# Two-layer adaLN kernel: modulation, weight splits, gates and down-weight scaling at other places of the first attention

## The diff under test

The modulation matmuls go from the second tile into the first, and the values' projection (V) from the first into the second. The first score task gets four filler matmuls of 512 columns ahead of it. GpSimd's first weight remainder waits for the first tile's maxima. The gates, the gated output weights and the biased residual go from GpSimd, spread over the third and fourth tile, to VectorE in one block behind the last tile's maxima. The gated down weights go from the fourth tile to GpSimd's work among the experts, in two halves of four experts, and TensorE's first down matmul waits for the first half only.

```diff
             if kind == "S":
-                sh["clock"].keep(pe, pv, att.keep["S"][k[0]])
+                first = att.causal and k == (0, 0, 0)
+                sh["clock"].keep(pe, pv, 4 * BANK if first else att.keep["S"][k[0]])
...
         def finish(e):
-            if e == 0:
-                pe.wait_ge(w["w3_scaled"], 6)
+            if e % EH == 0:
+                pe.wait_ge(w["w3_scaled"], 3 if e == 0 else 6)
...
         pool.wait_ge(sem["y_low_ready"], 1)
+        pool.wait_ge(self.w["mods_ready"], 2)
         nc.gpsimd.tensor_tensor(self.gh[:, :, :], self.h[:, :, :], spread(mods[:, 2, :]), ALU.mult)\
...
     between = {
-        (0, 2): [("Q", 1)], (0, 4): [("K", 1)], (0, 9): [("V", 0)],
-        (1, 3): [("MOD", 0)], (1, 4): [("MOD", 1)], (1, 9): [("MOD", 2)], (1, 10): [("MOD", 3)],
-        (3, 0): [("WO", 0)], (3, 11): [("W3", 2, 1)]}
+        (0, 1): [("MOD", 0)], (0, 2): [("Q", 1)], (0, 3): [("MOD", 1)], (0, 4): [("K", 1)],
+        (0, 6): [("MOD", 2)], (0, 9): [("MOD", 3)], (1, 3): [("V", 0)]}
     for n in range(4):
         between.setdefault((0, 5 + n), []).append(("KE", 1, n))
-    for e, n in enumerate((5, 9, 10, 11)):
-        between.setdefault((0, n), []).extend([("HIGH", e), ("LOW", e)])
-    for n in range(6):
-        between.setdefault((2, 2 * n), []).append(("GATES", n))
-    for n in range(5):
-        between.setdefault((3, 2 + 2 * n), []).append(("W3", n // 2, n % 2))
+    for e in range(EH):
+        between.setdefault((0, 9 + e) if e < 3 else (1, 0), []).append(("HIGH", e))
+        between.setdefault((1, 0), []).append(("LOW", e))
     a_tasks = L0.tasks(turned + [("MC", 0)] + halves + first(L0), between)
+    at = a_tasks.index(("M", L0.tiles - 1)) + 1
+    a_tasks[at:at] = [("GATES", 0), ("WO", 0)]
...
-                if kind == "GATES":
...
-                if kind == "WO":
...
+                if kind == "LOW":
+                    if k[0] == 0:
+
+                        pool.wait_ge(A.sem["max_ready"], 1)
                     low(pool, *k)
...
-                elif kind == "W3":
...
             moe.gpsimd(pool)
-            for e in range(EH, E):
-                low(pool, e)
+            pool.wait_ge(loaded["w3"], 48)
+            for half in range(2):
+                for k in range(3):
+                    w3 = m["w3"][0:CH[k], k, half * EH:(half + 1) * EH, :]
+                    gate = mods[0:CH[k], 1, 2, :].unsqueeze(1).broadcast_to([CH[k], EH, D])
+                    nc.gpsimd.tensor_tensor(w3, w3, gate, ALU.mult).then_inc(ready["w3"], 1)
+                for e in range(EH + 2 * half, EH + 2 * half + 2):
+                    low(pool, e)
...
+                elif kind == "GATES":
+
+                    for n in range(4):
+                        Slot(slots, "a", "MOD", n).wait_read(dve)
+                    scales, gates, signs = mods[:, :, 1, :], mods[:, :, 2, :], sign[:, :, :]
+                    nc.vector.tensor_scalar(scales, scales, 1.0, None, ALU.add).then_inc(ready["mods"], 1)
+                    gate_steps = Steps(dve, mod_chain)
+                    gate_steps.then(nc.vector.tensor_scalar(signs, gates, 0.0, 2.0, ALU.is_ge, ALU.mult))
...
+                elif kind == "WO":
+
+                    dve.wait_ge(ready["mods"], 2)
+                    dve.wait_ge(loaded["second"], 16 * SECOND)
+                    gate = mods[:, 0, 2, :]
+                    nc.vector.tensor_tensor(a["wo"][:, :], a["wo"][:, :], gate, ALU.mult).then_inc(ready["wo"], 1)
+                    nc.vector.tensor_tensor(a["bo"][:, :], a["bo"][:, :], gate, ALU.mult).then_inc(out_chain, 1)
+                    dve.wait_ge(out_chain, 1)
+                    nc.vector.tensor_tensor(X[:, :, :], X[:, :, :], spread(a["bo"][:, :]), ALU.add)\
+                        .then_inc(ready["x_biased"], 1)
```

More of the change, by code:

```diff
@@ L1301, in adaln_two_layers @@
         m["rstd"] = f["rstd"] = rstd
+        m["mods_ready"] = ready["mods"]
         x_updated = Slot(slots, "a", "P2", 1)
@@ L1377, in _ @@
             rstd.gpsimd(pool, A.rstd[:, :], A.mv[:, :, 1])
-            steps = Steps(pool, mod_chain)
             for kind, *k in a_tasks:
-                if kind == "GATES":
[L1382 to L1397, removed]
-                if kind == "WO":
[L1400 to L1409, removed]
+                if kind == "LOW":
+                    if k[0] == 0:
+                        pool.wait_ge(A.sem["max_ready"], 1)
                     low(pool, *k)
@@ L1477, in _ @@
                     nc.vector.tensor_copy(a["places"][:, :, :, :], places_raw).then_inc(ready["a_places"], 1)
+                elif kind == "GATES":
[5 more added lines that the diff above has]
+                    gate_steps.then(nc.vector.tensor_scalar(signs, gates, 0.0, 2.0, ALU.is_ge, ALU.mult))
+                    gate_steps.then(nc.vector.tensor_scalar(signs, signs, 1.0, None, ALU.subtract))
+                    gate_steps.then(nc.vector.tensor_tensor(gates, gates, signs, ALU.mult))
+                    gate_steps.then(nc.vector.tensor_scalar(gates, gates, 0.25, None, ALU.max))
+                    nc.vector.tensor_tensor(gates, gates, signs, ALU.mult).then_inc(ready["mods"], 1)
+                elif kind == "WO":
[7 more added lines that the diff above has]
+                        .then_inc(ready["x_biased"], 1)
                 else:
```

## The computation

```python
mod = (silu(c) @ wmod).reshape(8, 6, 1, 128)          # one for each layer
sa, ca, ga, sb, cb, gb = mod[:, 0], ..., mod[:, 5]
ga = (2 * (ga >= 0) - 1) * maximum(abs(ga), 0.25)      # gb the same
h = layernorm(x) * (1 + ca) + sa
x = x + ga * attention(h)     # 16 heads of 8, causal, ALiBi; out @ W_out + b_out
h = layernorm(x) * (1 + cb) + sb
x = x + gb * moe(h)           # rmsnorm, top 2 of 8 experts, silu(y W1) * (y W2), then W3; residual h
# second layer: attention of 8 heads, then a feed-forward part with FP4-quantized operands
```

## Where the time went without the edit

| | before |
|---|---|
| runs | 254.05, 254.01, 253.34 us |
| the profiled execution's own time | 252.82 us |
| its span on the slowest core | 250.8 us (all cores: 248.6 to 250.8) |
| TensorE busy | 222.3 us, 89% |
| VectorE busy | 155.5 us, 62% |
| ScalarE busy | 108.2 us, 43% |
| GpSimd busy | 64.1 us, 26% |
| chain that ended last, by engine | TensorE 62%, VectorE 20%, ScalarE 10%, issue 4% |
| mean granted TensorE clock of that core | 0.937 |

### One profiled run, no edit

How to read it: one execution, slowest core, us unless ns; L and a number is a source line. 1 busy time by engine, 2 the same in 40 slices (tenths; PEclk the granted TensorE clock), 3 DMA queues, 4 the chain that set the end, 5 groups by cost and what they waited for, 6 DMA issues and landing times.

```text
span 250.8 us, 3595 instructions; the slowest of 8 cores (248.6 to 250.8 us)
## 1 busy us (share of the span) xinstructions
PE 222.3 (89%) x1178; PEld 140.4 (56%) x1178; DVE 155.5 (62%) x474; ACT 108.2 (43%) x205; POOL 64.1 (26%) x75
## 2 busy tenths in 40 slices
PE   7879398988959788899896999999989999889894
PEld 3537264655643353688685888845545457356363
DVE  1456944667850066395889747583698773526983
ACT  2547248576725431443330433206328750751340
POOL 7102702488962222431292001040000000101000
PEclk9995759999976999999999999999999997997999
DMA  5796050000000007200000000000000000000001
GB/s 125 176 314 168 13 220 1 0 3 0 3 0 3 0 20 200 77 0 3 1 0 0 3 0 0 3 0 1 0 0 4 0 3 0 0 0 3 0 0 42
DMA packets 7071, 8.69 MB, mean 35 GB/s; under 512 B 2399, under 2 KB 5407, under 8 KB 7054
## 3 DMA queue, kind: packets, MB, share of 16 engines
q1 hardware_dynamic: 6334, 7.68, 10.6%
q10 hardware_dynamic: 720, 0.79, 1.3%
HBM read 8.20 MB, written 0.26 MB: 34 GB/s over the span
## 4 chain that ended last, share of the span: by engine, by line
PE 62%; DVE 20%; ACT 10%; issue 4%; DMA 2%; POOL 1%; DVEq 0%; ACTq 0%
PE banks L750 10%; PE banks L487 7%; PE banks L504 7%; PE banks L767 7%; PE banks L469 6%; PE banks L222 6%; PE banks L451 4%; PE banks L520 3%; ACT a_pt L582 2%; PE banks L473 2%; ACT c_pt L582 2%; DMA X<-in_x 2%; PE banks L1564 2%; DVE maxparts L652 1%; DVE maxparts L650 1%
## 5 line engine op out<-in xcount | busy, mean ns | idle before, releaser
L222 PE MATMUL banks<-zeros_bf 128*128 128x512 bf16 x165 | 41.4, 396 | 1.4 <-POOL zeros_bf L1371 1.4
L469 PE MATMUL banks<-head_keys,qs 128*128 128x512 f32 (+2 forms) x96 | 37.5, 435 | 2.3 <-issue 1.2
L637 DVE CUSTOM_DVE_ANT_0 sums<-banks,mask 128x256 bf16<-128x256 f32 (+2 forms) x64 | 28.4, 487 | 16.3 <-PE banks L469 15.9
L487 PE MATMUL banks<-qs,head_keys 128*128 128x512 f32 (+2 forms) x96 | 33.1, 404 | 3.4 <-ACT a_pt L582 1.9
L582 ACT ACTIVATE a_pt<-banks 128x384 f32<-128x384 f32 (+1 forms) x48 | 23.8, 530 | 10.2 <-PE banks L487 9.8
L487 PEld LDWEIGHTS banks<-qs,head_keys 128*128 128x128 f32 x96 | 17.6, 208 | 18.1 <-ACT a_pt L582 8.4
L222 PEld LDWEIGHTS banks<-zeros_bf 128*128 128x128 bf16 x165 | 15.9, 101 | 20.5 <-issue 4.9
L469 PEld LDWEIGHTS banks<-head_keys,qs 128*128 128x128 f32 x96 | 18.5, 207 | 12.3 <-issue 10.2
L767 PE MATMUL banks<-w,moe_hid 128*128 128x128 f32 (+1 forms) x192 | 22.9, 276 | 2.9 <-DVE X L889 2.9
L767 PEld LDWEIGHTS banks<-w,moe_hid 128*128 128x128 f32 (+1 forms) x192 | 22.4, 191 | 4.4 <-issue 3.7
L640 DVE TENSOR_REDUCE c_negmax<-banks 128x1 f32<-128x512 f32 x32 | 20.9, 686 | 5.7 <-PE banks L469 5.6
(11 more groups left out here) (215 smaller groups left out, 343.6 us busy)
## 6 DMA issues: line engine op xcount, KB each, us to landing
w_raw<-in_W1T SPq DMA_DIRECT2D x2, 704.0 KB, 6.7
w_raw<-in_W2T SPq DMA_DIRECT2D x2, 704.0 KB, 9.8
w<-in_W3T SPq DMA_DIRECT2D x2, 512.0 KB, 11.7
wv_wide<-in_Wv SPq DMA_DIRECT2D x1, 512.0 KB, 4.8
bv_wide<-in_bv SPq DMA_DIRECT2D x1, 512.0 KB, 5.7
a_pt<-in_wmod ACTq DMA_DIRECT2D x1, 384.0 KB, 9.9
w<-in_W3T SPq DMA_DIRECT2D x1, 384.0 KB, 13.3
X<-in_x SPq DMA_DIRECT2D x1, 256.0 KB, 4.2
```

Of the source, the lines that this page charges most:

```text
L222: self.nc.tensor.matmul(bank[:, 0:n], self.zeros[:, 0:P], self.zeros[:, 0:n], start=True, stop=True)
L469: last = nc.tensor.matmul(bank[:, c:c + att.keys(q)], qs[:, s, q * P:(q + 1) * P], self.head_keys(h)[:, 0:att.keys(q)], start=True, stop=True)
L487: last = nc.tensor.matmul(bank[:, c:c + S - first], self.head_keys(h)[:, kb * P:(kb + 1) * P], qs[:, s, first:S], start=True, stop=True)
L637: last = nc.vector.tensor_tensor_reduce(sums, bank[:, c:c + keys], sh["mask"][:, S - keys:S], 1.0, LOWEST, ALU.add, ALU.max, top)
```

## Timing with the edit

Run time went down by 3.6%.

The changed kernel takes 243.57 us in the median of six runs (243.27 to 244.93), the kernel before 253.68 us beside it. The ratio is 0.9639, with a 95% interval of 0.9611 to 0.9667: 3.6% faster, 9.2 us of 253.68 (the two medians alone differ by 10.1 us). The ratios in this document leave out executions in which part of the chip ran at a lower clock and took longer than the rest, and the medians keep them.

What follows compares the result with a forecast made beforehand. The prediction took the kernel as bound by TensorE (busy 89% of the span), its clock falling with waits for the row maxima. Sum: 254.0 - 4.5 - 2 - 1 + 0.5 = 247.0 us, range 243.0 to 251.0.

Steps and rivals of the forecast that it cites:

- Maximum parts: Ends of the first attention's tiles: two 16-column VectorE operations, no longer slowed beside GpSimd, give back 4.5 of 4.8 us.
- Clock fillers: First tile, ahead of the first score: no gain counted; named only as lower-clock work that could help delay the scores.
- the way to slower: Modulation matmuls and fillers delay first-tile scores 4 us, scaling stalls routing and first down matmuls 5 us: 256 us; slower 0.07.
- Modulation matmuls into idle time and relief behind: First tile: four matmuls fill idle time; stretch behind: fewer columns and a clock back sooner give 2 us.
- Clock before the last exponentials: Last tile, before its exponentials: the shorter wait may keep the clock above 0.63, worth an estimated 1 us.
- Gates on VectorE: Gates fall where VectorE is busy only 0.69 of 8.60 us, so they are free.
- Scaling among the experts: Among the experts: 7.6 us more GpSimd scaling beside VectorE's small routing operations, which have slack; about 0.5 us lost.
- as feared: Among the experts, in the slower case: scaling stalls routing and the first down matmuls for 5 us.

## Afterwards

### Why the forecast held in sum and missed in its terms

The forecast was 247.0 us, 243.0 to 251.0, and the kernel took 243.57: 9.2 us faster by the ratio, not 7. That the sum came this near is in part luck: a term put at nothing was worth 3.5 us, and one put at 2 us was worth nothing.

**The cause of the outcome.** Two mechanisms, in three parts of the change. (1) VectorE's two operations on the row maxima, 16 columns each, wait for the GpSimd operation beside them to end, and TensorE waits for them. With GpSimd's weight splits behind the first tile's maxima, and nothing else changed but the places of ScalarE's weight parts, the kernel before took 250.16 us and was 2.5 us faster (ratio 0.9902); with gates, gated output weights and down weights back on GpSimd, the changed kernel took 247.57 us and was 3.3 us slower (ratio to before 0.9771, where the changed kernel has 0.9639). (2) Four filler matmuls in an idle microsecond ahead of the first score hold TensorE's clock through the first tile, whose granted clock was 0.66 in the mean of the cores and 0.99 with them: alone in the kernel before they made it 3.5 us faster, at 249.09 us (ratio 0.9862). The sum is 9.3 us; the ratios multiplied, 0.9862 x 0.9902 x (0.9639 / 0.9771), give 0.963, and 0.964 was measured. Splits and fillers also add up when measured together: the kernel with only gates and weights put back contains both (and the moved matmuls) and has 0.9771, and the two alone multiplied give 0.9765. Moving the modulation matmuls, named first among the changes, shows no gain: with them and the values' projection put back the ratio is 0.9636 (0.9589 to 0.9683), and 0.9639 as changed.

**Maximum parts, forecast 4.5 us.** The step was that the two VectorE operations that write the maxima as rounded parts would no longer be slowed. Right in mechanism. On the slowest core the pair took 2.87 us in the first tile and takes 0.37. What the two parts that free it are worth together, 2.5 and 3.3 us, is 5.8 us, but it includes 1.2 us of clock behind the fourth tile, which the forecast counted apart. Without that it is about 4.6 us. In the changed kernel the hold on the splits (GpSimd's first one waits for the first tile's maxima) is worth more than alone: with it taken out, the kernel lost 1.66% or 4.2 us. Of that, 2.5 us are the stall; in the next stretch, 2.1 us longer, the clock was then 0.77 to 0.82 on all eight cores, while in the changed kernel it is 1.00 on five of them and 0.81 to 0.87 on three.

**Clock fillers, forecast nothing (and as a cost in the way to slower).** This is the term that failed: it was put at nothing without a reason, and was worth 3.5 us alone. (Taken out of the changed kernel the fillers cost 1.7 us, with intervals that overlap, so their worth there is open.) The forecast read the low clock of the second tile as a result of the stall before it, and took the fillers as neutral. The clock had fallen before the stall: in the kernel before, seven of eight cores had 0.62 to 0.68 in the first tile, from the first scores or soon behind them, and ahead of those scores TensorE idles 1.04 us. With the fillers alone the first maximum came at 26.7 us in the mean of the cores instead of 30.6; about 1.1 us of that are a shorter pair of maximum operations, as on three of the cores the splits came late for another reason, a wait for the weights.

**Modulation matmuls into idle time and relief behind, forecast 2 us.** Wrong. The step was that the four matmuls would fill TensorE's idle time in the first tile, busy 9.58 of 14.00 us. But each engine takes its tasks in the order of one list, and much of that idle time is a task waiting for another engine; a matmul put ahead of other tasks delays them. The moved matmuls made the first tile 2.1 us longer, one of them waiting 1.54 us for ScalarE to read its bank, and the second 2.3 us shorter. The result's second tile is 3.7 us shorter in the mean; 2.3 us are the moved matmuls, and what is left goes with the clock: its stretch takes 12.00 us at a granted clock of 1.00 and 14.50 at 0.81, with the same instructions.

**Clock before the last exponentials, forecast 1 us.** Half right. With gates and weights back on GpSimd the changed kernel took 1.2 us more from the last maximum to the experts, at a mean clock of 0.87 instead of 0.94. From before to after, though, the gain in this stretch is 0.4 us: the forecast read 0.63 from the slowest core, which had 0.88 from the last maximum to the experts while the mean of the cores was 0.92. Why the clock there was higher in the kernel before than with gates and weights put back stays open.

**Gates on VectorE, forecast free.** No cost shows: they raise its busy time behind the last maxima from 0.69 of 8.60 to 5.41 of 7.70 us, and from the last maximum to the experts the cores take 26.39 us in the mean instead of 26.77. The gates were not moved alone.

**Scaling among the experts, forecast 0.5 us lost.** Between before and after, 0.2 us were lost (150.15 to 150.38 us from the first expert matmul to the end); without it in the changed kernel the stretch took 150.49, so no cost shows. The routing operations are held, as feared (the gap of the two best, one of the first, takes 2.29 us instead of 1.23), but the experts take no longer for it.

On the mechanism, the Trainium skill (SBUF — State Buffer, section "Who interferes with whom") says that a VectorE operation with two SBUF inputs contends with a GpSimd operation that reads SBUF, that whichever starts first holds the port for the whole instruction, and that an operation with at most one SBUF input does not contend unless it runs in a two-port mode. The trace agrees: with the splits not held back, the subtraction, 0.19 us elsewhere, takes 1.59 us and ends 0.04 us behind the end of a split of 1.66 us, while the score maxima, with scores in PSUM and a mask in SBUF, take 0.42 us for 256 columns beside a split and without one. The CAST, with one SBUF input, is held as well (1.35 us instead of 0.18); in which mode it runs no view shows.

### What to carry to other kernels

Look for operations of a tenth of a microsecond that take a whole one: they wait for the engine beside them, and moving that engine's work behind them pays when the busiest engine waits for the result. Where TensorE idles for a microsecond ahead of a stretch that runs at a low clock, try filler matmuls no longer than that wait: here 1.03 us of them in an idle 1.04 us cost nothing and were worth more than the work that was moved. Read the granted clock stage by stage on every core, not on the slowest of one run alone: the time of eight cores is that of the slowest, so a clock that holds on half of the cores does not yet help the others.

### What the hardware showed beyond that

One program gives its cores different clocks in the same stretch. With the splits alone moved, four cores ran the first tile at 0.59 to 0.61 and four at 1.00; in the changed kernel three of eight still ran the second tile at 0.81 to 0.87, and their spans are 241.0 to 241.9 us where the others' are 237.1 to 239.9. The waits ahead of that stretch do not tell them apart: the fourth modulation matmul waits 1.54 us on cores that keep the clock (1, 3 and 6) as on those that lose it (0, 5 and 7). Why one core falls and its neighbour doesn't was not tried.

The hold works the other way too. Beside the last operation of VectorE's new block, the biased residual with two SBUF inputs, the mask selection of GpSimd took 1.11 us, and 0.64 us a little later without it, in the changed kernel's timeline. On each core of the changed kernel two of the 16 selections take 0.79 to 1.11 us; in the kernel before none takes over 0.70 us.

```profile
70.42 0.69 DVE L1471 TENSOR_TENSOR X<-X,a_bo 128x512 f32<-128x512 f32 x1
70.50 1.11 POOL L693 TENSOR_SCALAR_AFFINE_SELECT a_pt<-a_pt 128x512 f32<-128x512 f32 x1 [2.38 <-ACT a_pt L583]
73.26 0.64 POOL L693 TENSOR_SCALAR_AFFINE_SELECT a_pt<-a_pt 128x512 f32<-128x512 f32 x1 [1.65 <-ACT a_pt L583]
```
